# Two expert-mixed and binary convolutions on one core: raw padded images, a reordered opening, and GpSimd as adder of routing columns and of one expert

## The chip, the core and the metric

The kernel runs on one core of a Trainium2 chip. The metric is the device time of one execution in microseconds (us). The program is written engine by engine: TensorE multiplies, VectorE and ScalarE do the elementwise work, GpSimd (POOL in the profile) does small work and issues some transfers, SyncE issues the others. Each engine works through its own list in order, and the lists are tied together by semaphores.

## What is computed

The input x is 16 images of 128 channels by 32 by 32, in float32. Two residual layers follow each other:

```
x = x + silu(bn(sum_e route[b,e] * conv3x3(gn(x), w_experts[e])))   # 4 experts
x = x + conv3x3(gn(x), sign(W))
route[b,e] = sigmoid(mean_hw(gn(x)) @ w_route.T + b_route)
```

gn is a group norm over 32 groups of 4 channels, bn a scale and a shift per channel. As a convolution is linear, the kernel mixes the four expert kernels into one for each image before it convolves.

## The kernel before, in words

All 16 images lie in SBUF in one tensor `X`. An image i goes through these stages.

**Statistics of the first layer.** ScalarE computes the negative mean of each channel (`mean_in`) and the sum of squares (`var_in`). TensorE sums over the groups with small products (`group_mean`, `group_var`, or both in one as `group_stats`); ScalarE makes the variance (`variance`, `variances`), GpSimd raises it to the power -0.5 (`power`, L441), and ScalarE writes a bias (`bias`) and, for image 1 and later, the whole normalised plane `xn` with a border of zeros (`normalise`, L869). A chain c carries the first-layer statistics of image c and, from c = 3 on, also the second-layer statistics of image c - 3 (`LAG` = 3).

**Routing.** ScalarE scales the pooled deviation (`pooled_plane`), VectorE makes a column of four products per channel (`pool_routes`, L1143), TensorE sums these over the channels with a matrix of ones (`route_logits`, L528), ScalarE takes tanh and makes the four weights (`routing`, L875 and L877).

**Mixing.** ScalarE scales expert 0 into `U` (`mix`, L887); VectorE adds experts 1, 2 and 3, one instruction of 128x1152 each (`mix`, L1163), and makes the row combinations `UM` (`even_rows`, `kernel_rows`, L1172 to L1186).

**First convolution.** Image 0 is convolved directly, in nine taps and two halves (`direct_part`, L545), while everything else starts up. Images 1 to 15 use a transform over rows: VectorE makes six points per tile of four rows from `xn` (`all_rows` L1194, `inner_rows` L1203, `transform_minus`, `transform_plus`, `transform_ends`), TensorE multiplies each point by three column taps (`minus_points`, `plus_points`, `end_points`, all through L555), VectorE turns the products back (`inverse_sums`, `inverse_inner`, `inverse_outer`), and ScalarE applies the SiLU (L915).

**Residual and second layer.** GpSimd issues an accumulating transfer that adds y to the image (`residual`, L445). ScalarE takes the second variance (`var_mid`, L753) and writes the normalised plane twice, as float16 `hi` (L930) and float32 `hn` (L937); VectorE writes the rest `lo` (L1285). TensorE convolves hi and lo with the signs, 18 products each (`sign_half`, L590). ScalarE evacuates PSUM (`evacuate`, L969) and GpSimd issues a second accumulating transfer into the output (`add_output`, L450). SyncE loads all images ahead and stores each image once its residual is in it.

**The order of the work** is written out by hand, one list per engine. The loop over t on TensorE (L693) works on the points of image t and the signs of image t - 1. On GpSimd it is (L471):

```
for t in range(1, B + 1):
    power(t + LAG - 1)
    if 0 <= t - 2 < B - LATE:
        add_output(t - 2)
    if ND <= t < B and t not in DVE_RESIDUAL:
        residual(t)
```

On ScalarE each turn of the loop (L1009) runs: mid variance of image t - 1, variances of chain c = t + 2, minus copy, evacuation, bias, hi, pooled column, hn, normalised plane of image c, SiLU of image t, mean of image c + 1, routing and mix of image c, variance of image c + 1. On VectorE (L1432) it runs: transform of image t + 1, first mix, inverse of image t, pooled column of image t + 2, lo of image t - 1, two more mixes and the point kernels of image t + 1. TensorE's `route_logits(c)` stands between hi and lo of the signs.

In the opening VectorE also takes the statistics of images 0 and 1 (`part_stats`, `aggregate`, `columns`), between the twelve partial mixes of image 0.

Of the kernel before, what the change touches and what calls it, by code (L numbers as in the profile page):

```python
# [33 lines left out]

# [20 lines left out]
RING = 3  # L56
QUARTERS = 4
# [8 lines left out]
def build(nc, x, w_experts, w_sign, params, out):  # L66
# [5 lines left out]
    with ExitStack() as ctx:  # L72
# [9 lines left out]
        X = sb("X", [C, B * HW])  # L82
# [4 lines left out]
        xn = [sb(f"xn{p}", [C, PH, W]) for p in range(RING)]  # L87
# [40 lines left out]
        parts = {i: sb(f"parts{i}", [C, n, 6]) for i, n in ((0, QUARTERS), (1, 2))}  # L128
        agg = {i: sb(f"agg{i}", [C, 2]) for i in (0, 1)}
# [24 lines left out]
        zr = sb("zr", [C, B])  # L154
        pooled = sb("pooled", [C, B, E])
        th = sb("th", [C, B, E])
# [45 lines left out]
        logits_ready = sem("logits_ready")  # L202
        th_ready = sem("th_ready")
# [5 lines left out]
        xn_ready = sem("xn_ready")  # L209
        xn_top_ready = sem("xn_top_ready")  # L210
# [45 lines left out]
        def img(i):  # L256
            return X[:, i * HW:(i + 1) * HW]

# [18 lines left out]
        def mixes_before(t):  # L277

            return len(DIRECT_PARTS) * (E - 1) * min(t, ND) + (E - 1) * rank(t)
# [152 lines left out]
        def _(pool):  # L432
# [25 lines left out]
            for p in range(RING):  # L458
                g.memset(xn[p][:, 0:PH:PH - 1, :], 0.0).then_inc(zeroed, 1)
# [11 lines left out]
            for t in range(1, B + 1):  # L471
                power(t + LAG - 1)
                if 0 <= t - 2 < B - LATE:
                    add_output(t - 2)
                if ND <= t < B and t not in DVE_RESIDUAL:
                    residual(t)

        @block.tensor
        def _(pe):
# [10 lines left out]
            def wait_bank(c):  # L490

                if c > 2:
                    wait(pe, nbias_mid_ready, c - LAG)
                    pe.wait_ge(nbias_in_ready, min(c, B))
                    pe.wait_ge(dev_ready, min(c, B) - 1)
                    pe.wait_ge(th_ready, min(c, B))
# [10 lines left out]
            def group_var(c):  # L507
# [22 lines left out]
            def direct_part(i, part, half, some=slice(None)):  # L530
# [12 lines left out]
                for kx in taps[some]:  # L543
# [3 lines left out]
                             xn[i % RING][:, r0 + ky:r1 + ky, c0 + kx - 1:c1 + kx - 1],  # L547
# [20 lines left out]
            def plus_points(t):  # L568
                r = rank(t)
                pe.wait_ge(v_ready, 5 * r + 4)  # L570
                wait(pe, sums_ready, 2 * r)
                for j, k in enumerate((P1, P2)):
                    pe.wait_ge(kernel_ready, 4 * r + k + 1)
                    mm = point(t, pa, j, k, UM[t % 2][:, k, :])
                mm.then_inc(m_ready, 1)
# [106 lines left out]
            route_logits(1)  # L682
            direct_part(0, 2, 0, slice(1, 3))
            direct_part(0, 2, 1, slice(0, 2))
            group_mean(2)
            direct_part(0, 2, 1, slice(2, 3))
            direct_part(0, 3, 0, slice(0, 1))
            group_var(2)
            direct_part(0, 3, 0, slice(1, 3))
            direct_part(0, 3, 1)  # L690
            route_logits(2)

            for t in range(1, B + 1):  # L693
                c = t + LAG - 1
                if t < B:
# [31 lines left out]
        def _(act):  # L727
# [132 lines left out]
            def normalise(i):  # L860
                if i - RING >= ND:
                    act.wait_ge(v_ready, 5 * (rank(i - RING) + 1))
                elif i - RING >= 0:
                    act.wait_ge(direct_ready, 2 * (i - RING + 1))
                normalise_rows(i, 0, H)

            def normalise_rows(i, first, last):
                act.wait_ge(nbias_in_ready, i + 1)
                activation(xn[i % RING][:, 1 + first:1 + last, :],  # L869
# [3 lines left out]
            def routing(i):  # L873
                act.wait_ge(logits_ready, i + 1)
                activation(th[:, i, :], logits(i), ACT.Tanh, scale=0.5).then_inc(th_ready, 1)  # L875
                act.wait_ge(th_ready, i + 1)
                activation(route[:, i, :], th[:, i, :], ACT.Copy, bias=0.5, scale=0.5).then_inc(route_ready, 1)  # L877

            def mix(i):
# [60 lines left out]
            def last_hi():  # L940
# [8 lines left out]
                activation(last_rest(hi), xn[1][:, LAST_ROWS:H + 1, :], ACT.Copy,  # L949
# [25 lines left out]
            act.wait_ge(zeroed, 5 + RING)  # L975
# [4 lines left out]
            mix_first_part(0, 1)  # L980
            mix_first_part(0, 2)
            deviations(1)
            mix_first_part(0, 3)
            variance(1)
            bias(1, IN)
            pooled_plane(1)
            normalise(1)
            routing(1)
            mix(1)
            mean_in(2)  # L990
            var_in(2)
            deviations(2)
            sign_weights()
            variance(2)
            mean_in(3)
            bias(2, IN)
            pooled_plane(2)
            normalise(2)
            var_in(3)
            silu(0)  # L1000
            mean_mid(0)
            routing(2)
            mix(2)
# [5 lines left out]
            for t in range(1, B):  # L1009
                c = t + LAG - 1  # L1010
                if t > 1:
                    var_mid(t - 1)
                    add_variance(c, MID)
                variances(c)
# [13 lines left out]
                if c < B:  # L1028
                    normalise(c)
# [6 lines left out]
                if c < B:  # L1036
                    routing(c)
                    mix(c)
# [4 lines left out]
                if c + 1 < B:  # L1043
                    add_variance(c + 1, IN)
            last_mean()
# [8 lines left out]
        def _(dve):  # L1054
# [24 lines left out]
            def bn_scales():  # L1079
# [3 lines left out]
                v.tensor_scalar(bn_tiles[:], bn_full[:], INVERSE_SCALE / ACT_SCALE, None, ALU.mult) \  # L1083
# [48 lines left out]
            def top_rows():  # L1132
                dve.wait_ge(nbias_in_ready, 1)
                dve.wait_ge(zeroed, 4 + RING)
                last = H // 2 + 1
                v.tensor_scalar(xn[0][:, 1:1 + last, :], img(0).rearrange("p (h w) -> p h w", h=H)[:, 0:last, :],
# [19 lines left out]
            def mix(i, e):  # L1156
                if i < ND or i >= B:
                    return
                if e == 1:
                    dve.wait_ge(mix_first, firsts_before(i) + 1)  # L1160
                else:
                    dve.wait_ge(mixed, mixes_before(i) + e - 1)
# [26 lines left out]
            def all_rows(i):  # L1189

                if i < ND or i >= B:
                    return
                dve.wait_ge(xn_ready, i + 1)
                v.scalar_tensor_tensor(out=flat3(e_rows[:]), in0=flat(xn[i % RING][:, 0:H, :]), scalar=-4.0,  # L1194
                                       in1=flat(xn[i % RING][:, 2:2 + H, :]), op0=ALU.mult, op1=ALU.add) \
                 .then_inc(e_ready, 1)

            def inner_rows(i):
# [3 lines left out]
                rows = lambda first: xn[i % RING][:, first:first + H, :].rearrange("p (t k) w -> p t (k w)", k=TROWS)  # L1202
# [14 lines left out]
            def transform_plus(i):  # L1217
                if i < ND or i >= B:
                    return
                vi = V[i % 2]  # L1220
                v.tensor_tensor(vi[:, :, P1, :], e_rows[:, :, 2, :], e_rows[:, :, 1, :], ALU.add) \
                 .then_inc(v_ready, 1)
# [83 lines left out]
            def centre_last():  # L1306
# [6 lines left out]
                v.tensor_scalar(xn[1][:, 1:1 + H, :], img(i).rearrange("p (h w) -> p h w", h=H), last_gm[:, 0:1], None,  # L1313
                                ALU.add).then_inc(centred, 1)

            def last_rows_of_points():
# [3 lines left out]
                v.scalar_tensor_tensor(out=flat3(e_rows[:, 0:LAST_TILES]), in0=flat(xn[1][:, 0:n, :]), scalar=-4.0,  # L1320
                                       in1=flat(xn[1][:, 2:2 + n, :]), op0=ALU.mult, op1=ALU.add) \
                 .then_inc(last_e_ready, 1)
                rows = lambda first: xn[1][:, first:first + n, :].rearrange("p (t k) w -> p t (k w)", k=TROWS)
# [164 lines left out]
```

## Time and profile before

| | us |
|---|---|
| median of three runs (273.0 to 273.46) | 273.15 |
| the profiled execution, device time | 273.31 |
| its span, first to last instruction | 271.5 |
| TensorE busy | 264.0 |
| VectorE busy | 255.3 |
| ScalarE busy | 219.6 |
| GpSimd busy | 43.5 |

The span is what the profiler saw, the device time has 1.8 us more around it. [...]

### The profile page before, as it was taken

The numbers are of one execution on the slowest core, as the hardware profiler recorded it, in microseconds if no ns is written. First come the engines' busy times: TensorE is split into PE (matmuls) and PEld (weight loads), VectorE is DVE, ScalarE is ACT, GpSimd is POOL, SyncE is SP. The second block draws the span as 40 slices with busy tenths as digits, with TensorE's granted clock in tenths as the row PEclk, the third lists the DMA queues.
The fourth block names the chain that finished last, engine by engine and source line by source line (L and its number), as shares of the span: only waits on it lengthen the run. The fifth ranks groups of instructions, "written<-read, shape, count | busy, mean of one in ns | idle before, by whom it ended". The sixth has DMA issues, their size and how long they took to land.

```text
span 271.5 us, 4138 instructions
## 1 busy us (share of the span) xinstructions
PE 264.0 (97%) x1339; PEld 183.0 (67%) x1339; DVE 255.3 (94%) x466; ACT 219.6 (81%) x450; POOL 43.5 (16%) x63
## 2 busy tenths in 40 slices
PE   8899999999999999999999999999999999999993
PEld 8544856758485766859586675848576685858663
DVE  5899999999999999999999999999999999995985
ACT  2489988998979798897979799897979895735870
POOL 3011020312112021212112021211202121210110
PEclk9999999999999999999999999999999999999999
DMA  7998836453726545261735545271645536272507
GB/s 215 417 374 304 303 140 154 62 115 72 141 80 96 138 78 154 34 123 78 126 109 77 154 63 121 69 138 77 100 135 77 154 38 121 81 134 97 77 2 155
DMA packets 10245, 35.20 MB, mean 130 GB/s; under 512 B 1264, under 2 KB 1904, under 8 KB 10224
## 3 DMA queue, kind: packets, MB, share of 16 engines
q0 software_dynamic: 4176, 15.21, 33.3%
q1 hardware_dynamic: 5616, 19.34, 18.7%
q10 hardware_dynamic: 432, 0.39, 0.4%
q8 instruction: 11, 0.18, 0.3%
q14 instruction: 10, 0.08, 0.1%
HBM read 11.34 MB, written 16.25 MB: 102 GB/s over the span
## 4 chain that ended last, share of the span: by engine, by line
PE 87%; DVE 8%; ACT 2%; issue 1%; POOL 1%; DVEq 0%; POOLq 0%
PE pc L590 40%; PE pb L555 14%; PE pa L555 14%; PE pe_ L555 13%; DVE U L1163 3%; PE pd L484 2%; PE pd L545 1%; POOL rstd L441 1%; PE ps L524 1%; PE ps L528 1%; DVE e_rows L1194 0%; ACT xn L869 0%; DVE lo L1285 0%; DVE U L1153 0%; DVE even L1172 0%
## 5 line engine op out<-in xcount | busy, mean ns | idle before, releaser
L1163 DVE SCALAR_TENSOR_TENSOR U<-we,route,U 128x1152 f32<-128x1152 f32 x45 | 63.6, 1412 | 0.6
L590 PE MATMUL pc<-lo,ws 128*128 128x496 f16 (+3 forms) x270 | 62.0, 375 | 0.0
L590 PE MATMUL pc<-hi,ws 128*128 128x496 f16 (+3 forms) x270 | 59.8, 375 | 0.5 <-ACT hi L930 0.5
L590 PEld LDWEIGHTS pc<-hi,ws 128*128 128x128 f16 x270 | 26.4, 98 | 30.0 <-issue 0.9
L590 PEld LDWEIGHTS pc<-lo,ws 128*128 128x128 f16 x270 | 27.7, 106 | 26.3
L555 PE MATMUL pb<-V,UM 128*128 128x256 f32 (+1 forms) x180 | 40.6, 375 | 0.6 <-DVE UM L1183 0.6
L555 PE MATMUL pe_<-V,U 128*128 128x256 f32 (+1 forms) x180 | 40.6, 375 | 0.0
L555 PE MATMUL pa<-V,UM 128*128 128x256 f32 (+1 forms) x180 | 40.5, 374 | 0.0
L555 PEld LDWEIGHTS pb<-V,UM 128*128 128x128 f32 x180 | 34.0, 190 | 5.9 <-issue 1.1
L441 POOL TENSOR_TENSOR rstd<-ve,nhalf 128x2 f32<-128x2 f32 (+1 forms) x19 | 15.4, 811 | 139.6 <-ACT ve L845 116.1
L555 PEld LDWEIGHTS pe_<-V,U 128*128 128x128 f32 x180 | 34.1, 190 | 3.8
L555 PEld LDWEIGHTS pa<-V,UM 128*128 128x128 f32 x180 | 34.1, 190 | 3.5
L753 ACT ACTIVATE junk_mid<-X,stats 128x1024 f32<-128x1024 f32 x15 | 17.2, 1148 | 7.2 <-DMA X<-y 5.9
L445 POOL DMA_DIRECT2D X<-y x14 | 12.4, 883 | 59.8 <-ACT y L915 59.8
L930 ACT ACTIVATE hi<-X,nbias,rstd 128x1024 f16<-128x1024 f32 (+2 forms) x16 | 18.9, 1187 | 0.5
L887 ACT ACTIVATE U<-we,route 128x1152 f32<-128x1152 f32 x15 | 18.9, 1258 | 0.5
L869 ACT ACTIVATE xn<-X,nbias,rstd 128x1024 f32<-128x1024 f32 (+1 forms) x16 | 19.2, 1200 | 0.0
L1194 DVE SCALAR_TENSOR_TENSOR e_rows<-xn 128x1024 f32<-128x1024 f32 x15 | 18.2, 1217 | 0.3 <-ACT xn L869 0.3
L937 ACT ACTIVATE hn<-X,nbias,rstd 128x1024 f32<-128x1024 f32 x15 | 18.4, 1229 | 0.0
L915 ACT ACTIVATE y<-y,bn_shift,bn_tiles 128x1024 f32<-128x1024 f32 x14 | 17.2, 1229 | 1.3 <-DVE y L1264 1.3
L1285 DVE TENSOR_TENSOR lo<-hn,hi 128x1024 f16<-128x1024 f32 x15 | 18.2, 1215 | 0.0
L839 ACT ACTIVATE gdev<-ps,base 128x2 f32<-128x2 f32 (+1 forms) x15 | 3.9, 262 | 16.3 <-PE ps L524 16.2
(165 smaller groups left out, 408.8 us busy)
## 6 DMA issues: line engine op xcount, KB each, us to landing
X<-x SPq DMA_DIRECT2D x15, 512.0 KB, 5.3
out<-X SPq DMA_DIRECT2D x15, 512.0 KB, 2.6
out<-ev POOLq DMA_DIRECT2D x15, 512.0 KB, 5.5
X<-y POOLq DMA_DIRECT2D x14, 512.0 KB, 4.5
we<-w_experts SPq DMA_DIRECT2D x2, 768.0 KB, 8.4
ws_raw<-w_sign SPq DMA_DIRECT2D x1, 576.0 KB, 10.8
we<-w_experts SPq DMA_DIRECT2D x1, 512.0 KB, 6.4
out<-X SPq DMA_DIRECT2D x1, 384.0 KB, 2.8
```

The source lines that it names most:

```text
L441: g.tensor_tensor(rstd[:, c, a:b], ve[:, c, a:b], nhalf[:, a:b], ALU.pow).then_inc(rstd_ready, 1)
L555: mm = mm_(bank[:, :, j, c0:c1], tap_weights(weights, kx), V[t % 2][:, :, k, c0 + kx - 1:c1 + kx - 1], start=(n == 0), stop=(n == K - 1))
L590: mm = mm_(rows[:, r0 - first // W:r1 - first // W, c0:c1], ws[:, tap * C:(tap + 1) * C], plane((hi, lo)[part], i)[:, r0 + ky - 1:r1 + ky ...
L753: activation(junk["mid"][:], img(i), ACT.Square, bias=nm(c, MID), accum_out=var[:, c, MID:MID + 1]).then_inc(var_mid_ready, 1)
L869: activation(xn[i % RING][:, 1 + first:1 + last, :], img(i).rearrange("p (h w) -> p h w", h=H)[:, first:last, :], ACT.Identity, bias=nbias ...
L887: activation(nine(U[i % RING]), expert(0), ACT.Copy, scale=route[:, i, 0:1]).then_inc(mix_first, 1)
L915: activation(flat3(y[i % 2][:]), flat3(y[i % 2][:]), ACT.Silu, bias=bn_shift[:, 0:1], scale=bn_tiles[:, 0:1], accum_out=ysum[:, i:i + 1]). ...
L930: activation(plane(hi, i)[:, first:last, :], img(i).rearrange("p (h w) -> p h w", h=H)[:, first:last, :], ACT.Identity, bias=nbias[:, c, M ...
L937: activation(hn[:], img(i), ACT.Identity, bias=nbias[:, c, MID:MID + 1], scale=rstd[:, c, MID:MID + 1]).then_inc(hn_ready, 1)
L1163: v.scalar_tensor_tensor(out=nine(U[i % RING]), in0=expert(e), scalar=route[:, i, e:e + 1], in1=nine(U[i % RING]), op0=ALU.mult, op1=ALU.a ...
L1194: v.scalar_tensor_tensor(out=flat3(e_rows[:]), in0=flat(xn[i % RING][:, 0:H, :]), scalar=-4.0, in1=flat(xn[i % RING][:, 2:2 + H, :]), op0= ...
L1285: v.tensor_tensor(lo[i % 2][:, 0:HW], hn[:], hi[i % 2][:, 0:HW], ALU.subtract).then_inc(lo_ready, 1)
```

## The change

**Raw padded images.** Each image gets a row above and below it in `X`. The transform of images 1 to 15 reads the raw image; `pads` writes the group mean into the border rows and `centring` two copies of it, of which one corrects the point P1. The scale 1/sigma moves into the route weights, and `normalise` and `bias(.., IN)` go for these images. `xn` remains for image 0 and for the last image.

**Opening.** Image 1's statistics move from VectorE to ScalarE, between the partial mixes of image 0; several ScalarE and TensorE steps change places, the variance products of images 1 and 2 also wait for the centre, and the plus points are issued in two halves with the first full `group_stats` between them.

**Sum of the routing columns.** For images 3 to 15 TensorE's `route_logits` goes; GpSimd sums the columns with `partition_all_reduce`, as the last step of its turn. ScalarE's `routing` and `mix` go to the end of its turn.

**Second expert.** For images 3 to 15 ScalarE scales expert 1 into a buffer `scaled`, GpSimd adds it to `U`, and VectorE mixes experts 2 and 3 alone.

```diff
-        X = sb("X", [C, B * HW])
+        X = sb("X", [C, B, PH, W])
...
+            def add_scaled(i):
+                pool.wait_ge(mix_first, firsts_before(i) + 1)
+                pool.wait_ge(scaled_ready, i - SCALED_FROM + 1)
+                u = flat(U[i % RING][:])
+                g.tensor_tensor(u, u, scaled[:], ALU.add).then_inc(scaled_added, 1)
+
+            def sum_pooled(c):
+                pool.wait_ge(pooled_ready, c + 1)
+                g.partition_all_reduce(pooled_sum[:, c, :], pooled[:, c, :], channels=C, reduce_op=bass.bass_isa.ReduceOp.add) \
+                 .then_inc(pooled_sum_ready, 1)
...
             for t in range(1, B + 1):
                 power(t + LAG - 1)
+                if SCALED_FROM <= t + 1 < B:
+                    add_scaled(t + 1)
                 if 0 <= t - 2 < B - LATE:
                     add_output(t - 2)
                 if ND <= t < B and t not in DVE_RESIDUAL:
                     residual(t)
+                if t + LAG - 1 < B:
+                    sum_pooled(t + LAG - 1)
...
                 else:
                     pe.wait_ge(spread_ready, columns_to(c))
+                    if c < LAG:
+                        pe.wait_ge(centre_ready, 2 * c)
...
-                    plus_points(t)
+                    plus_point(t, 0)
                     if t == 1:
                         group_stats(c)
+                    plus_point(t, 1)
                     end_points(t)
...
                     sign_half(t - 1, 0, 1)
-                    if c < B:
-                        route_logits(c)
                     sign_half(t - 1, 1, 0)
...
+            def centring(i):
+
+                if in_one(i):
+                    act.wait_ge(gvar_ready, i + 1)
+                else:
+                    act.wait_ge(gnm_ready, gnm_chain(i))
+                for n, factor in enumerate((1.0, P1_SUM)):
+                    activation(centre[:, i, n:n + 1], gnm(i, IN), ACT.Copy, scale=-factor).then_inc(centre_ready, 1)
+
+            def pads(i):
+                act.wait_ge(centre_ready, 2 * i)
+                activation(X[:, i, 0:PH:PH - 1, :], ones[:, 0:2 * W].rearrange("p (a w) -> p a w", a=2), ACT.Copy,
+                           scale=centre[:, i, 0:1]).then_inc(pads_ready, 1)
...
             def routing(i):
-                act.wait_ge(logits_ready, i + 1)
-                activation(th[:, i, :], logits(i), ACT.Tanh, scale=0.5).then_inc(th_ready, 1)
+                if i < LAG:
+                    act.wait_ge(logits_ready, i + 1)
+                else:
+                    act.wait_ge(pooled_sum_ready, i - LAG + 1)
+                activation(th[:, i, :], logits(i) if i < LAG else pooled_sum[:, i, :], ACT.Tanh, scale=0.5).then_inc(th_ready, 1)
                 act.wait_ge(th_ready, i + 1)
...
+            def scale_second(i):
+
+                wait(act, scaled_added, i - SCALED_FROM)
+                activation(scaled[:].rearrange("p (g n) -> p g n", n=C), expert(1), ACT.Copy,
+                           scale=route[:, i, 1:2]).then_inc(scaled_ready, 1)
...
                     var_mid(t - 1)
                     add_variance(c, MID)
+                if SCALED_FROM <= t + 1 < B:
+                    scale_second(t + 1)
                 variances(c)
...
                 deviation(c)
+                if c < B:
+                    centring(c)
+                    pads(c)
                 bias(c, MID)
                 split_hi(t - 1)
                 if c < B:
-                    bias(c, IN)
                     pooled_plane(c)
                 split_hn(t - 1)
...
-                if c < B:
-                    normalise(c)
                 if t > 1:
                     silu(t)
...
-                if c < B:
-                    routing(c)
-                    mix(c)
                 if c + 1 < B:
                     var_in(c + 1)
...
                     add_variance(c + 1, IN)
+                if c < B:
+                    routing(c)
+                    mix(c)
```

## Rows read from the trace of the kernel before

**Rows 1.** The page: the span, and each engine's busy time.

```profile
span 271.5 us, 4138 instructions
PE 264.0 (97%) x1339; PEld 183.0 (67%) x1339; DVE 255.3 (94%) x466; ACT 219.6 (81%) x450; POOL 43.5 (16%) x63
```

**Rows 2.** The chain of waits in order of time: start, length, engine and line.

```profile
122.04 2.54 PE pb L555 x12
...
133.80 0.12 PE ps L528 x2
...
137.54 2.54 PE pb L555 x12
...
233.09 0.12 PE ps L524 x2
```

**Rows 3.** Busy time by stretch: length, PE, PEld, DVE, ACT, POOL, clock, DMA share, GB/s.

```profile
137.50:153.00 15.50, 15.50 (x78) 10.81 (x77) 15.21 (x27) 13.83 (x29) 2.51 (x3) 1.00 0.49 103
```

**Rows 4.** Who waited for whom, TensorE: us in total, times, longest.

```profile
PE pb L555 <- DVE UM L1183: 0.6, 2, 0.3
PE pc L590 <- ACT hi L930: 0.5, 1, 0.5
```

**Rows 5.** Instructions in order of time, ScalarE, 131 to 147 us: start, length.

```profile
131.24 1.23 ACT L915 ACTIVATE y<-y,bn_shift,bn_tiles 128x1024 f32<-128x1024 f32 x1
...
133.95 0.17 ACT L875 ACTIVATE th<-ps 128x4 f32<-128x4 f32 x1
...
135.56 1.13 ACT L739 ACTIVATE junk_var<-X,stats 128x1024 f32<-128x1024 f32 x1
...
137.43 1.15 ACT L753 ACTIVATE junk_mid<-X,stats 128x1024 f32<-128x1024 f32 x1
...
138.76 0.29 ACT L812 ACTIVATE stats<-dev,var 128x1 f32<-128x1 f32 x1
140.23 0.26 ACT L839 ACTIVATE gdev<-ps,base 128x2 f32<-128x2 f32 x1 [1.18 <-PE ps L524]
...
141.16 0.60 ACT L904 ACTIVATE minus<-pb 128x512 f32<-128x512 f32 x1
...
143.00 1.24 ACT L930 ACTIVATE hi<-X,nbias,rstd 128x1024 f16<-128x1024 f32 x1
...
144.48 1.23 ACT L937 ACTIVATE hn<-X,nbias,rstd 128x1024 f32<-128x1024 f32 x1
145.61 1.23 ACT L869 ACTIVATE xn<-X,nbias,rstd 128x1024 f32<-128x1024 f32 x1
```

**Rows 6.** Groups of instructions by line, VectorE's mixes: busy time, mean ns, idle before.

```profile
L1163 DVE SCALAR_TENSOR_TENSOR U<-we,route,U 128x1152 f32<-128x1152 f32 x45 | 63.6, 1412 | 0.6
```

**Rows 7.** Instructions in order of time, GpSimd: start, length, idle before and releaser.

```profile
1.06 0.10 POOL L455 MEMSET epsilon<- 128x1 f32 x1
1.19 0.49 POOL L456 IOTA gdist<- 128x128 int32 x1
...
7.12 0.55 POOL L441 TENSOR_TENSOR rstd<-ve,nhalf 128x1 f32<-128x1 f32 x1 [1.19 <-DVE ve L1123]
...
39.69 1.05 POOL L445 DMA_DIRECT2D X<-y  x1 [4.86 <-ACT y L915]
48.34 1.37 POOL L441 TENSOR_TENSOR rstd<-ve,nhalf 128x2 f32<-128x2 f32 x1 [7.60 <-ACT ve L845]
...
132.86 0.87 POOL L445 DMA_DIRECT2D X<-y  x1 [4.23 <-ACT y L915]
```

**Rows 8.** DMA issues: count, KB each, median us from issue to landing.

```profile
X<-x SPq DMA_DIRECT2D x15, 512.0 KB, 5.3
...
we<-w_experts SPq DMA_DIRECT2D x2, 768.0 KB, 8.4
ws_raw<-w_sign SPq DMA_DIRECT2D x1, 576.0 KB, 10.8
...
prm<-params SPq DMA_DIRECT2D x1, 6.0 KB, 2.9
```

More of the change, by code:

```diff
@@ L56 @@
 RING = 3
+SCALED_FROM = 3
 QUARTERS = 4
@@ L86, in build @@
         even = sb("even", [C, 2, KCO])
-        xn = [sb(f"xn{p}", [C, PH, W]) for p in range(RING)]
+        xn = sb("xn", [C, PH, W])
         e_rows = sb("e_rows", [C, TILES, TROWS, W])
@@ L154, in build @@
         zr = sb("zr", [C, B])
+        centre = sb("centre", [C, B, 2])
+        scaled = sb("scaled", [C, K * KCO])
         pooled = sb("pooled", [C, B, E])
+        pooled_sum = sb("pooled_sum", [C, B, E])
         th = sb("th", [C, B, E])
@@ L277, in mixes_before, with first_mix @@
         def mixes_before(t):
-            return len(DIRECT_PARTS) * (E - 1) * min(t, ND) + (E - 1) * rank(t)
+            return len(DIRECT_PARTS) * (E - 1) * min(t, ND) + sum(E - first_mix(i) for i in range(ND, t))
+        def first_mix(i):
+            return 2 if i >= SCALED_FROM else 1
         def firsts_before(t):
@@ L457, in _ @@
              .then_inc(gdist_ready, 1)
-            for p in range(RING):
-                g.memset(xn[p][:, 0:PH:PH - 1, :], 0.0).then_inc(zeroed, 1)
+            g.memset(xn[:, 0:PH:PH - 1, :], 0.0).then_inc(zeroed, 1)
             g.memset(epsilon[:, 1:2], GN_EPS / LAST_SCALE ** 2).then_inc(zeroed, 1)
@@ L566, in minus_points, with plus_point @@
                 mm.then_inc(m_ready, 1)
-            def plus_points(t):
+            def plus_point(t, j):
                 r = rank(t)
+                k = (P1, P2)[j]
                 pe.wait_ge(v_ready, 5 * r + 4)
                 wait(pe, sums_ready, 2 * r)
[L572 to L575, printed above, removed]
+                pe.wait_ge(kernel_ready, 4 * r + k + 1)
+                mm = point(t, pa, j, k, UM[t % 2][:, k, :])
+                if j == 1:
+                    mm.then_inc(m_ready, 1)
             def end_points(t):
@@ L980, in _ @@
             mix_first_part(0, 1)
+            mean_in(1)
             mix_first_part(0, 2)
+            var_in(1)
+            mix_first_part(0, 3)
             deviations(1)
-            mix_first_part(0, 3)
+            centring(1)
+            pads(1)
             variance(1)
-            bias(1, IN)
+            mean_in(2)
             pooled_plane(1)
-            normalise(1)
+            var_in(2)
             routing(1)
             mix(1)
-            mean_in(2)
-            var_in(2)
             deviations(2)
-            sign_weights()
+            centring(2)
+            pads(2)
             variance(2)
             mean_in(3)
-            bias(2, IN)
             pooled_plane(2)
-            normalise(2)
             var_in(3)
+            routing(2)
+            mix(2)
+            sign_weights()
             silu(0)
             mean_mid(0)
-            routing(2)
-            mix(2)
             squares(LAG)
@@ L1201, in inner_rows @@
                     return
-                rows = lambda first: xn[i % RING][:, first:first + H, :].rearrange("p (t k) w -> p t (k w)", k=TROWS)
+                rows = lambda first: X[:, i, first:first + H, :].rearrange("p (t k) w -> p t (k w)", k=TROWS)
                 v.tensor_tensor(f_rows[:].rearrange("p t k w -> p t (k w)"), rows(2)[:, :, W:3 * W],
@@ L1220, in transform_plus @@
                 vi = V[i % 2]
-                v.tensor_tensor(vi[:, :, P1, :], e_rows[:, :, 2, :], e_rows[:, :, 1, :], ALU.add) \
-                 .then_inc(v_ready, 1)
+                v.scalar_tensor_tensor(out=vi[:, :, P1, :], in0=e_rows[:, :, 2, :], scalar=centre[:, i, 1:2],
+                                       in1=e_rows[:, :, 1, :], op0=ALU.add, op1=ALU.add).then_inc(v_ready, 1)
                 v.scalar_tensor_tensor(out=vi[:, :, P2, :], in0=f_rows[:, :, 0, :], scalar=2.0,
@@ L1407, in _ @@
                     mix_part(part, x)
-            part_stats(1, 1)
-            aggregate(1)
-            columns(1)
+            bn_factor()
+            bn_scales()
+            bn_offset()
             for x in (1, 2, 3):
                 mix_part(2, x)
-            bn_factor()
-            mix_part(3, 1)
-            bn_scales()
-            mix_part(3, 2)
+            for x in (1, 2, 3):
+                mix_part(3, x)
             pool_routes(1)
-            mix_part(3, 3)
-            bn_offset()
             all_rows(1)
@@ L1442, in _ @@
                 transform_ends(t + 1)
-                if t > 1:
-                    mix(t + 1, 1)
+                mix(t + 1, 1)
                 inverse_sums(t)
```

88 lines of the change are left out of this document (47 added, 41 removed).

## The prediction

> **What bounds the kernel now.** I read the busy shares first: TensorE 97%, VectorE 94%, ScalarE 81%, GpSimd 16% [rows 1]. A share is an average, so next came the chain of waits in order of time. From the first points of one image to those of the next it holds nothing but TensorE work, 137.54 - 122.04 = 15.50 us [rows 2], and the table by stretch has TensorE busy 15.50 of 15.50 us and VectorE 15.21 [rows 3]. In the steady part nothing but TensorE work counts, while VectorE has 0.3 us to spare per image. TensorE waits only in the opening: 0.6 us for the point kernels of images 1 and 2, 0.5 us for the first hi plane [rows 4]. Last I followed one image through ScalarE and GpSimd, because the change puts a GpSimd result into ScalarE's queue.
>
> **The sum.** It is made against the profiled execution: 271.5 us of span and 1.8 us around it, 273.31 us, which is 0.16 above the median of the three runs.
>
> **Raw images.** ScalarE loses the normalised plane and its bias (a full plane costs about 1.13 us from start to start, as the hn plane does [rows 5]) and gains two copies of the centre and one pad write, three short instructions of which I count 0.6 us together. The scale moves into the route, the mean into the pads and the P1 transform, whose instruction keeps its shape. None of this is on TensorE's path in the steady part.
>
> **Head.** VectorE loses image 1's statistics, ScalarE gains them between the first mixes; the variance product of image 1 now also waits for the centre, with TensorE queued behind it. I take the two against each other: 0.5 us later there (the two centre copies and a share of the statistics in front of it), up to 1.1 us of the waits [rows 4] gone. Splitting the plus points lets the statistics product of chain 3 in earlier. Together a gain of 0.6 us, bounds a loss of 0.5 and a gain of 1.1.
>
> **Logits.** The product that leaves TensorE takes 0.12 us per image [rows 2], 13 times: 1.5 us less.
>
> **Second expert.** ScalarE gains a plane-sized scaling for each of 13 images, VectorE loses one mix of 1.41 us [rows 6], GpSimd gains an add of 128x1152. No row shows a GpSimd add of that size. From below it is VectorE's 1.41 us for the same shape; from above the iota, 0.49 us for 128 columns, hence 4.4 us for 1152 [rows 7]. I take 2.6, between them. It stands behind the power on GpSimd and ahead of the two accumulating transfers; at this value it ends before the SiLU that the second transfer waits for, so it costs nothing on the path.
>
> **The sum on GpSimd.** This term decides. The instruction itself has no row. Its nearest is the power, 0.55 us undisturbed [rows 7]; I take 0.75. But the compiled program matters too. [...] 
>
> Now one period, from the end of a sum, by start-to-start times [rows 5]:
> - Route and first mix 135.56 - 133.95 = 1.6; the mid variance 138.76 - 137.43 = 1.3 and 0.3 for adding it. The statistics product on TensorE can start at 3.4 us, counting the gaps.
> - Scaling the second expert (1.2, as the first mix) covers that product; the variances take 1.0 (140.23 to 141.16 and the end of the last). GpSimd can take the power at 5.3 us, if the reload is over.
> - From L904 to hi 143.00 - 141.16 = 1.85, of which the bias ahead of hi is 0.3, and 0.6 more for centre and pads: the bias at 7.4, hi at 7.7. From hi to hn 1.48, less the input bias that goes, 0.15, and hn 145.61 - 144.48 = 1.13: the SiLU at 10.2.
> - From the SiLU's start to the residual's issue 132.86 - 131.24 = 1.6, the issue 0.9 [rows 5, 7]. The queue is free at 12.7.
> - Reload 7.4, sum 0.75: 20.85. The reload back and the power end at 7.4 + 0.75 = 8.15, past the bias at 7.4, which adds 0.75.
>
> The period is 21.6 us instead of 15.5: GpSimd's queue is a loop through ScalarE, and TensorE, about 15.4 us of work, stands idle for some 6 us per image. ScalarE's wait for the sum holds mix, mid variance and statistics behind it; TensorE waits at the statistics product.
>
> Sum: the first residual issue ends at 39.69 + 1.05 = 40.7 [rows 7]; the first sum ends 8.15 later, at 48.9; 12 periods of 21.55 give 307.5 for the last one. Before, the statistics product of chain 16 starts at 233.09 [rows 2] and 38.4 us follow to the end; it now starts 3.45 after that sum, and one reload back still adds 0.75: 307.5 + 3.45 + 38.4 + 0.75 = 350.1, with the 1.8 us around it 352. The 1.5 us off TensorE are swallowed. With 5.3 us per reload the period is 18.7 and the time 315; with 8.4 it is 23.55 and 378; with 2.9, 284; with 10.8, 440. TensorE's clock is granted in full in these stretches [rows 3], but it never stands still for 6 us in them, so a lower clock behind each gap is possible and unpriced: it pushes upward.
>
> **Rivals.**
> [...]
> 2. No exchange, but the add holds VectorE off. The power takes 0.55 us where VectorE waits and 1.37 beside its back-to-back work [rows 7], so the two do get in each other's way. VectorE would have 15.2 - 1.4 + 2.6 = 16.4 us per image against 15.5, 0.9 us over, 13 times, less the 2.1 above: 283 us; with the add at 4.4 it is 306. Against it: in the steady part the add falls where VectorE waits for TensorE and then reads PSUM. [...]
> 3. The change does less than it says: gains and losses cancel within 0.5 us, 273.3. For it speaks that all but the logits is off TensorE's path; against it, that TensorE's queue does become shorter.
>
> **How the numbers follow.** The exchange 0.84, rival 1 0.11, rival 2 0.03, rival 3 0.02. About 0.2% (0.5 us) is what a measurement of this kernel can tell from no change. Slower is the exchange and rival 2, 0.87; faster 0.11; same 0.02. The likeliest case's own range is 310 to 410: below it a reload of under 5 us, above it one of over 9.6. It holds nearly all of that case, about 8 in 10 over all; the other cases lie outside.
>
> **What would show it.** Right: power and sum on GpSimd about 7 us apart from their neighbours with no work between, a period near 21 us, tanh waiting for the sum for several microseconds each image, TensorE at some 75%, VectorE's two mixes still 1.4 us each, no logits product after the third. Each step by itself: the wait of the tanh gives the reload ahead of the sum, a wait of the bias for the power the one behind it. Wrong: sum and power close behind their neighbours, TensorE still gapless at 15.4 us (rival 1), or VectorE gapless with mixes or row transforms stretched (rival 2).

## The result and the profile after

| | before | after |
|---|---|---|
| median of the runs, us | 273.3 (273.0 to 273.72, 4 runs) | 360.56 (360.23 to 361.11, 4 runs) |
| span of the profiled execution, us | 271.5 | 358.4 |

The changed kernel is slower: 1.3191 times the kernel before, 95% interval 1.3174 to 1.3208. That is 87.3 us, or 6.7 for each of the 13 images whose routing column GpSimd sums. The page of the changed kernel:

```profile
span 358.4 us, 4225 instructions
PE 293.2 (82%) x1313; PEld 198.3 (55%) x1313; DVE 240.2 (67%) x448; ACT 229.6 (64%) x482; POOL 89.3 (25%) x87
...
PEclk9999978989789896998969989699896998969998
...
PE 69%; issue 17%; DVE 10%; DMA 3%; SPq 1%; ACT 0%; DVEq 0%; ACTq 0%
```

No engine is near its limit any more: TensorE falls from 97% [rows 1] to 82%, and 17% of the chain that ended last is "issue", time in which an engine waited for nothing that the profile can show. The granted clock, 1.000 over the execution before, now has dips (PEclk, in tenths; 0.902 on average).

Who waited for whom in the changed kernel (total, times, longest):

```profile
DVE sums L1299 <- PE pa L586: 103.8, 13, 8.6
POOL pooled_sum L470 <- issue: 78.9, 13, 6.5
ACT th L916 <- POOL pooled_sum L470: 68.2, 13, 7.6
...
PE ps L555 <- issue: 55.7, 14, 4.4
...
POOL rstd L456 <- issue: 34.0, 5, 7.0
ACT y L967 <- DVE y L1325: 24.8, 13, 2.8
```

GpSimd stands still 13 times ahead of the sum, 78.9 / 13 = 6.07 us each, and about as long ahead of the power that follows (6.8 us in the five cases that are put down to "issue" alone). ScalarE waits for the sum 13 times, TensorE then 55.7 us at the statistics product. GpSimd in order of time (start, length, idle before and releaser), the first sum, one period, and the last sum:

```profile
46.95 0.65 POOL L470 PARTITION_ALL_REDUCE pooled_sum<-pooled  x1 [5.82 <-issue]
...
150.39 0.87 POOL L460 DMA_DIRECT2D X<-y  x1 [2.63 <-ACT y L967]
157.51 0.78 POOL L470 PARTITION_ALL_REDUCE pooled_sum<-pooled  x1 [6.25 <-issue]
165.00 0.73 POOL L456 TENSOR_TENSOR rstd<-ve,nhalf 128x2 f32<-128x2 f32 x1 [6.71 <-issue]
165.72 2.62 POOL L466 TENSOR_TENSOR U<-U,scaled 128x1152 f32<-128x1152 f32 x1
...
171.97 0.87 POOL L460 DMA_DIRECT2D X<-y  x1 [2.64 <-ACT y L967]
...
312.08 1.16 POOL L470 PARTITION_ALL_REDUCE pooled_sum<-pooled  x1 [5.88 <-issue]
```

The residual's issue ends at 151.26, the sum at 158.29, the next residual's issue at 172.84: 7.03 + 14.55 = 21.58 us for this period, where the kernel before needed 15.50 [rows 2]. From the end of the first sum (47.60) to that of the last (313.24) are 12 periods of 22.14 us on average.

The same period on ScalarE:

```profile
158.32 0.20 ACT L916 ACTIVATE th<-pooled_sum 128x4 f32<-128x4 f32 x1 [5.08 <-POOL pooled_sum L470]
...
165.78 0.24 ACT L882 ACTIVATE nbias<-ps,rstd 128x1 f32<-128x1 f32 x1
...
170.33 1.24 ACT L967 ACTIVATE y<-y,bn_shift,bn_tiles 128x1024 f32<-128x1024 f32 x1 [1.71 <-DVE y L1325]
```

The SiLU (L967) waits 1.71 us for VectorE's y, which the prediction does not have. Two things keep y late. The first shows in the chain of waits and the table by stretch (length, PE, PEld, DVE, ACT, POOL, clock, DMA share, GB/s) of this period:

```profile
157.72 4.24 issue
...
162.94 3.76 PE pa L586 x12
```

```profile
157.72:161.96 4.24, 0.00 (x0) 0.03 (x1) 1.60 (x4) 3.48 (x7) 0.57 (x1) 0.99 0.07 30
161.96:166.50 4.54, 4.54 (x15) 3.88 (x16) 0.00 (x0) 4.41 (x13) 1.50 (x2) 0.63 0.00 0
166.50:169.10 2.60, 2.60 (x14) 2.23 (x14) 2.29 (x5) 2.12 (x3) 2.60 (x2) 1.00 0.00 0
```

TensorE does nothing for 4.24 us. In the 4.54 us behind it the granted clock is 0.63 on average: 0.50 from 161.96 to 165.00, 0.71 in the half microsecond after that, and 1.00 from 165.50 on. The twelve plus points take 3.76 us on the chain; twelve points take 2.54 before [rows 2], at a clock of 1.00 [rows 3]. The second is GpSimd's addition, which ends at 168.34: the first outer row (VectorE, 128x256) starts beside it at 168.02, takes 0.60 us and ends 0.28 us behind it. By form, VectorE's rows of the inverse have 654 ns for it and 416 for its twin right behind.

```profile
168.02 0.60 DVE L1305 SCALAR_TENSOR_TENSOR outer<-sums 128x256 f32<-128x256 f32 x1
...
L1305 DVE SCALAR_TENSOR_TENSOR outer<-sums 128x256 f32<-128x256 f32 x15 | 9.8, 654 | 0.0
L1308 DVE SCALAR_TENSOR_TENSOR outer<-diffs 128x256 f32<-128x256 f32 x15 | 6.2, 416 | 0.0
```

### The profile page after: what moved, and what is told of

It reads as the page before. It is cut to its first block, busy times and chain, and to the rows that moved or that the text cites. A ratio compares the mean times of both kernels' runs of the same rounds, so it can differ in the third digit from the quotient of the medians.

```text
span 358.4 us, 4225 instructions
## 1 busy us (share of the span) xinstructions
PE 293.2 (82%) x1313; PEld 198.3 (55%) x1313; DVE 240.2 (67%) x448; ACT 229.6 (64%) x482; POOL 89.3 (25%) x87
## 2 busy tenths in 40 slices
DMA packets 10246, 35.21 MB, mean 98 GB/s; under 512 B 1264, under 2 KB 1904, under 8 KB 10224
## 4 chain that ended last, share of the span: by engine, by line
PE 69%; issue 17%; DVE 10%; DMA 3%; SPq 1%; ACT 0%; DVEq 0%; ACTq 0%
PE pc L622 28%; PE pa L586 17%; PE pb L586 11%; PE pe_ L586 7%; PE pd L576 3%; DMA we<-w_experts 3%; PE ps L555 2%; DVE U L1223 2%; DVE lo L1346 2%; DVE outer L1305 1%; DVE y L1325 1%; DVE sums L1299 1%; DVE diffs L1300 1%; DVE outer L1308 0%; DVE y L1317 0%
## 5 line engine op out<-in xcount | busy, mean ns | idle before, releaser
L1299 DVE TENSOR_TENSOR sums<-pa,minus 128x512 f32<-128x512 f32 x15 | 10.4, 691 | 103.8 <-PE pa L586 103.8
L622 PE MATMUL pc<-lo,ws 128*128 128x496 f16 (+3 forms) x270 | 64.7, 385 | 1.8 <-DVE lo L1346 1.8
L586 PE MATMUL pa<-V,UM 128*128 128x256 f32 (+1 forms) x180 | 63.8, 529 | 0.0
L586 PEld LDWEIGHTS pa<-V,UM 128*128 128x128 f32 x180 | 51.8, 288 | 10.3
L555 PE MATMUL ps<-stats,gmat 128*128 128x4 f32 (+1 forms) x30 | 7.7, 327 | 55.7 <-issue 55.7
L916 ACT ACTIVATE th<-pooled_sum 128x4 f32<-128x4 f32 x13 | 2.7, 205 | 68.2 <-POOL pooled_sum L470 68.2
L1223 DVE SCALAR_TENSOR_TENSOR U<-we,route,U 128x1152 f32<-128x1152 f32 x32 | 45.1, 1410 | 0.0
L622 PEld LDWEIGHTS pc<-hi,ws 128*128 128x128 f16 x270 | 26.4, 98 | 29.3
L555 PEld LDWEIGHTS ps<-stats,gmat 128*128 128x128 f32 x30 | 7.0, 287 | 60.8 <-issue 60.8
L466 POOL TENSOR_TENSOR U<-U,scaled 128x1152 f32<-128x1152 f32 x13 | 34.1, 2620 | 0.0
L967 ACT ACTIVATE y<-y,bn_shift,bn_tiles 128x1024 f32<-128x1024 f32 x14 | 17.4, 1240 | 24.8 <-DVE y L1325 24.8
L470 POOL PARTITION_ALL_REDUCE pooled_sum<-pooled x13 | 11.9, 918 | 78.9 <-issue 78.9
```

What stands on the lines that cost most here:

```text
L466: g.tensor_tensor(u, u, scaled[:], ALU.add).then_inc(scaled_added, 1)
L470: g.partition_all_reduce(pooled_sum[:, c, :], pooled[:, c, :], channels=C, reduce_op=bass.bass_isa.ReduceOp.add) \
L555: mm_(gstats(c, 0, 4, step), gmat[:], stats[:, c, 0:4:step], start=True, stop=True).then_inc(gvar_ready, 1)
L586: mm = mm_(bank[:, :, j, c0:c1], tap_weights(weights, kx), V[t % 2][:, :, k, c0 + kx - 1:c1 + kx - 1], start=(n == 0), stop=(n == K - 1))
L622: mm = mm_(rows[:, r0 - first // W:r1 - first // W, c0:c1], ws[:, tap * C:(tap + 1) * C], plane((hi, lo)[part], i)[:, r0 + ky - 1:r1 + ky ...
L967: activation(flat3(y[i % 2][:]), flat3(y[i % 2][:]), ACT.Silu, bias=bn_shift[:, 0:1], scale=bn_tiles[:, 0:1], accum_out=ysum[:, i:i + 1]). ...
```

## Experiments

All are edits of the changed kernel, whose median is the 360.56 us above; it was not run again beside them. The kernel before was, with 273.2 to 273.3 beside every one of them.

### Is it the sum, its place, or its kind?

**The logits back on TensorE**, everything else of the change kept:

```diff
-                if t + LAG - 1 < B:
-                    sum_pooled(t + LAG - 1)
...
+                    if c < B:
+                        route_logits(c)
...
-                activation(th[:, i, :], logits(i) if i < LAG else pooled_sum[:, i, :], ACT.Tanh, scale=0.5).then_inc(th_ready, 1)
+                activation(th[:, i, :], logits(i), ACT.Tanh, scale=0.5).then_inc(th_ready, 1)
```

> The changed kernel with the routing sums given back to TensorE for images 3 to 15 (its 128x4 product between hi and lo, the wait for the tanh in front of the statistics product) and no sum on GpSimd; raw images, reordered opening and the shared second expert stay. Theory A (GpSimd exchanges code twice per image, and the exchange lies in a loop through ScalarE): no gap of 5.8 to 7 us left on GpSimd, a period of 15.5 us, 271 to 274 us. Theory B (the add of 2.62 us on GpSimd and the scaling of expert 1 on ScalarE make the loop long): most of the 87 us stays, over 330 us.

Measured: 275.48 us (275.2 to 276.7), ratio 1.0086 (1.0065 to 1.0108), clock 1.00. Of the 87.3 us, 85.1 hang on the sum. The rest of the change is no gain either: it loses 2.2 us against the kernel before, and the 275.48 lies outside the 271 to 274 expected.

**Another instruction in the sum's place**, a tensor_tensor as the power and the addition are:

```diff
-                g.partition_all_reduce(pooled_sum[:, c, :], pooled[:, c, :], channels=C, reduce_op=bass.bass_isa.ReduceOp.add) \
+                g.tensor_tensor(pooled_sum[:, c, :], pooled[:, c, :], pooled[:, c, :], ALU.add) \
```

> The changed kernel with partition_all_reduce replaced by a tensor_tensor add of the pooled columns to themselves: same place in GpSimd's queue, same waits, same readers, but no sum over the channels, so the routes are other numbers. Theory A (code exchange): the add needs the code that is loaded, so the gaps ahead of it and ahead of the power go, TensorE is gapless at 15.4 us per image, 270 to 273 us, some 1.5 us under the kernel with the product on TensorE. Theory B (the place in the queue, behind the residual's transfer, is what costs): ScalarE still waits about 5 us per image for it, over 340 us.

Measured: 275.49 us (275.35 to 275.98), ratio 1.0080 (1.0062 to 1.0098). GpSimd in order of time:

```profile
149.17 0.87 POOL L460 DMA_DIRECT2D X<-y  x1 [2.79 <-ACT y L967]
149.75 1.72 POOL L470 TENSOR_TENSOR pooled_sum<-pooled 128x4 f32<-128x4 f32 x1
157.74 0.94 POOL L456 TENSOR_TENSOR rstd<-ve,nhalf 128x2 f32<-128x2 f32 x1 [6.27 <-ACT ve L876]
```

It starts without a pause, and the power behind it waits only for ScalarE's ve. So neither the place in the queue nor ScalarE's wait for GpSimd costs anything that shows; the kind of instruction does. TensorE has no logits product here and the time is that of the run before, above the 270 to 273 expected: the 1.5 us are swallowed.

**Twice the exchanges per image**, by a second, unused sum and a small addition ahead of the real one (into two tiles of their own):

```diff
+                g.partition_all_reduce(spare[:, c, :], pooled[:, c, :], channels=C, reduce_op=bass.bass_isa.ReduceOp.add)
+                g.tensor_tensor(spare_add[:, c, :], nhalf[:], nhalf[:], ALU.add)
```

> The changed kernel with the suspected cost doubled: ahead of each sum GpSimd also does a second partition_all_reduce of the same column into an unread tile and a 128x2 tensor_tensor add, so four exchanges per image instead of two. Theory A: two more gaps of 6.2 to 7 us and about 1.5 us of instructions per image, 13 times, 180 to 200 us more, 540 to 560 us. If the gaps are waits for data or for the transfer in flight instead: the added instructions cost their own 1.5 us, 375 to 385 us.

Measured, one run: 539.18 us, 178.6 more than the changed kernel, or 13.7 per image, and 0.8 under the range expected.

```profile
225.51 1.02 POOL L472 PARTITION_ALL_REDUCE spare<-pooled  x1 [6.02 <-issue]
233.70 0.18 POOL L473 TENSOR_TENSOR spare_add<-nhalf 128x2 f32<-128x2 f32 x1 [7.16 <-issue]
239.88 0.44 POOL L474 PARTITION_ALL_REDUCE pooled_sum<-pooled  x1 [6.00 <-issue]
```

**The sum kept, but nobody reads it** (the routing takes TensorE's product again, as in the first run, and `sum_pooled` stays):

```diff
+                    if c < B:
+                        route_logits(c)
...
-                activation(th[:, i, :], logits(i) if i < LAG else pooled_sum[:, i, :], ACT.Tanh, scale=0.5).then_inc(th_ready, 1)
+                activation(th[:, i, :], logits(i), ACT.Tanh, scale=0.5).then_inc(th_ready, 1)
```

> The changed kernel with the routes taken from TensorE's product again while GpSimd still does the sums, which nobody reads. ScalarE no longer waits for the sum; GpSimd's queue with its two exchanges stays ahead of each power. Theory A with the loop through GpSimd's own queue: sum, exchange, power, bias, hi, hn, SiLU, residual, exchange add up to 19.8 us, 336 to 342 us. If ScalarE's wait for the sum is the whole loss: 275 to 280 us.

Measured, one run: 335.01 us, 1 under the range expected. Waits, and GpSimd in order of time:

```profile
ACT nbias L885 <- POOL rstd L456: 51.6, 15, 4.8
...
PE pc L623 <- ACT hi L982: 39.7, 13, 4.4
```

```profile
139.92 0.87 POOL L460 DMA_DIRECT2D X<-y  x1 [0.82 <-ACT y L967]
147.02 0.65 POOL L470 PARTITION_ALL_REDUCE pooled_sum<-pooled  x1 [6.24 <-issue]
155.39 0.73 POOL L456 TENSOR_TENSOR rstd<-ve,nhalf 128x2 f32<-128x2 f32 x1 [7.72 <-issue]
...
160.53 0.87 POOL L460 DMA_DIRECT2D X<-y  x1 [0.82 <-ACT y L967]
```

The two gaps in GpSimd's queue (6.24 and 7.72 us here) alone make a period of 20.61 us: now the power is late, with it bias and hi. The wait for the sum is only where the gaps happened to show in the changed kernel; without it 61.7 of the 87.3 us remain.

### What keeps y late?

**No second expert on GpSimd**, the sum kept (VectorE mixes three experts again):

```diff
-SCALED_FROM = 3
+SCALED_FROM = B
```

> The changed kernel with VectorE mixing three experts for all images: no scaling of expert 1 on ScalarE, no add on GpSimd; the sum on GpSimd stays. Theory A: the power still needs other code than the sum, 13 pairs of exchanges remain, 353 to 358 us. Theory B (the add and the scaling are what costs): 280 to 300 us.

Measured: 358.05 us (356.91 to 359.23), 2.5 less. The outer row is back at 415 ns, yet the SiLU still waits for y as before:

```profile
ACT y L967 <- DVE y L1325: 24.5, 13, 3.0
```

**TensorE kept at work in the gap**, 60 dummy products ahead of the statistics product, so that its clock stays up:

```diff
+                        if t < B - 1:
+                            pe.wait_ge(silu_ready, 1)
+                            warm(60)
```

> The changed kernel with 60 products of 128x128 of ones into an unused bank, in TensorE's gap ahead of the statistics product, for images 2 to 14. They take 3.3 us of a gap of 4.4 us and compute nothing that is read. Theory: the lower granted clock after the gap stretches the six products of P1 and P2 from 2.54 to about 3.95 us, the rows of y come 1.4 us later and ScalarE's SiLU waits 1.7 us for them; with the clock held the period falls from 21.6 to about 20.2 us, 342 to 345 us. If the clock is off the loop: 359 to 362 us.

Measured: 357.19 us (356.11 to 358.39), 3.4 less, not the 15.6 to 18.6 expected. The clock is 0.999 and the plus points are back at 375 ns each. But VectorE, now earlier, runs into the addition. VectorE and GpSimd in order of time:

```profile
165.94 2.73 DVE L1308 SCALAR_TENSOR_TENSOR outer<-sums 128x256 f32<-128x256 f32 x1
168.59 0.41 DVE L1311 SCALAR_TENSOR_TENSOR outer<-diffs 128x256 f32<-128x256 f32 x1
```

```profile
165.76 2.62 POOL L466 TENSOR_TENSOR U<-U,scaled 128x1152 f32<-128x1152 f32 x1
```

A row of 0.41 us takes 2.73, until 0.29 us after the addition ends at 168.38. So the two causes stand side by side, and taking away one only shows the other.

**Both taken away**, the two edits above together:

```diff
-SCALED_FROM = 3
+SCALED_FROM = B
...
+                            warm(60)
```

> The same as e3, and with the 60 products of e4 in TensorE's gap. In e4 they kept the clock at full speed, but the rows of y came no earlier, because outer stood 2.7 us behind GpSimd's add. Theory D: clock and add hold the same rows, and either alone is enough to keep them late; with both gone the SiLU starts right after hn, 1.5 to 1.7 us earlier per image, 335 to 342 us. If the rows of y are not in the loop: as e3, 353 to 358 us.

Measured: 331.23 us (329.73 to 333.19), 29.3 less than the changed kernel, 2.25 per image, where the two alone gave 2.5 and 3.4 in all; it is 3.8 under the range expected. The SiLU's wait for y, and GpSimd in order of time:

```profile
ACT y L970 <- DVE y L1328: 0.2, 1, 0.2
```

```profile
140.70 0.87 POOL L460 DMA_DIRECT2D X<-y  x1 [3.40 <-ACT y L970]
147.57 0.86 POOL L470 PARTITION_ALL_REDUCE pooled_sum<-pooled  x1 [6.00 <-issue]
155.37 0.73 POOL L456 TENSOR_TENSOR rstd<-ve,nhalf 128x2 f32<-128x2 f32 x1 [6.94 <-ACT ev L1024]
...
160.52 0.87 POOL L460 DMA_DIRECT2D X<-y  x1 [3.40 <-ACT y L970]
```

From the end of a sum, 148.43, to the end of the residual's issue, 161.39, this kernel has 12.96 us. The edit takes away ScalarE's scaling of expert 1 too, 1.24 us, but that is not where the gain lies: the bias follows the end of the sum by 7.71 us here and by 7.49 in the changed kernel, as it now waits 0.54 us for the power.

### The 2.2 us that are left without the sum

With the logits on TensorE the period is 15.73 us instead of 15.50. Its chain of waits:

```profile
134.40 3.78 PE pc L621 x17
...
143.70 0.69 DVE sums L1297
144.39 0.60 DVE diffs L1298
144.99 0.82 DVE outer L1303
145.81 0.33 DVE outer L1306
...
147.60 1.33 DVE U L1221
148.94 1.15 DVE lo L1344
...
150.13 3.78 PE pc L621 x17
```

The outer row stands behind GpSimd's addition again, 0.82 us against 0.33 for its twin, and the mix of expert 2, lo and TensorE's lo products follow from it. Was the cause VectorE's order, with lo now behind a mix?

**Lo ahead of that mix**, on top of the first run's edit:

```diff
-                mix(t + 1, 2)
                 low_part(t - 1)
+                mix(t + 1, 2)
```

> The kernel with the routing product on TensorE (as in e1), and VectorE's lo of image t - 1 ahead of the mix of expert 2, where the changed kernel has it behind. Theory C: what e1 still loses against the kernel before (2.2 us) is the late lo, since VectorE has one more mix of 1.41 us ahead of it and its outer rows wait for GpSimd's add (0.82 instead of 0.41 us): then the period falls from 15.7 to 15.5 us and the time to 272.5 to 273.2 us. Rival: the loss lies in the opening or in what ScalarE gained, then 275 to 276 us.

Measured: 277.22 us (276.92 to 278.39), ratio 1.0157 (1.0133 to 1.0181). The theory that the order makes the loss fell: the time grew, past the rival's range too. TensorE now waits at the next image's points, whose kernels VectorE makes behind lo and both mixes, and the outer row takes 1302 ns on average:

```profile
PEld pb L585 <- issue: 6.8, 15, 0.5
```

**Logits on TensorE and no second expert on GpSimd**, and the same **with lo ahead of the second mix**: what is left is the raw images, the opening and the order of VectorE's work. The first run's edit and

```diff
-SCALED_FROM = 3
+SCALED_FROM = B
```

and in the second of them also

```diff
-                mix(t + 1, 2)
                 low_part(t - 1)
+                mix(t + 1, 2)
```

> This is the kernel with the logits back on TensorE, and without the second expert's scaling and GpSimd's addition: only the raw padded images, the new order of the opening and the new place of the inverse transform are left. Theory D (what is left of the loss, +2.2 us, is GpSimd's addition standing ahead of the outer row, since the mix taken away stood in VectorE's waiting time): the period goes back to 15.5 us and the time to 272.5 to 273.5 us. Rival (the loss lies in the order of VectorE's work, or in the first transform's longer instruction): 274.5 to 276 us, with the period still at 15.6 or more.

> As the run with raw images and the new opening alone, with the low part of the scores ahead of the second mix, the order that the kernel before has. Theory D: 272.5 to 273.5 us as well, the period 15.5 us, and the opening of the new kernel is then at most 0.4 us ahead of the old one. Rival (the order of VectorE's work matters, since the low part comes late behind two mixes): this run is at least 1 us faster than the one without the low part moved.

Measured: 273.1 us (272.8 to 274.05), ratio 0.9994 (0.9983 to 1.0006), and 273.35 us (272.67 to 274.35), ratio 0.9997 (0.9982 to 1.0012). The period is 15.50 in both, the outer row 416 ns. So the 2.2 us belong to the second expert's part, and the raw images and the opening give nothing that can be measured. The points of image 2 begin at 43.70 us in one of these profiles and at 44.74 in the other, against 44.19 in the kernel before: between the two the opening moves by more than the 0.6 us of gain that was forecast.

**The addition kept, the mix of expert 2 back in VectorE's waiting time**, ahead of the inverse, with the first run's edit, lo ahead of the last mix and GpSimd's addition behind the mix of expert 2:

```diff
-                mix(t + 1, 1)
+                mix(t + 1, first_mix(t + 1))
                 inverse_sums(t)
...
-                mix(t + 1, 2)
+                if first_mix(t + 1) == 1:
+                    mix(t + 1, 2)
```

> As the run with the logits on TensorE and the low part moved ahead, with GpSimd's addition kept, but VectorE's mix of expert 2 stands ahead of the inverse transform, in its waiting time, and GpSimd adds the scaled expert 1 behind it; the last mix follows the low part. Theory D: from the first instruction of the inverse to the end of the point kernels VectorE has one mix less (1.41 us) and at most the addition's hold more (about 1.4 us), so the period is 15.5 to 15.55 us and the time 272.5 to 274 us. Rival (any addition on GpSimd in this loop costs the 0.2 to 0.4 us per image seen before, wherever the mix stands): 275.5 to 277.5 us.

Measured: 277.22 us (276.42 to 277.8), ratio 1.0137 (1.0110 to 1.0164): a miss of the theory on record, inside the rival's range. The outer row by form, and TensorE's weight loads in order of time:

```profile
L1303 DVE SCALAR_TENSOR_TENSOR outer<-sums 128x256 f32<-128x256 f32 x15 | 20.5, 1369 | 0.0
```

```profile
141.56 0.30 PEld L554 LDWEIGHTS ps<-stats,gmat 128*128 128x128 f32 x2 [0.35 <-issue]
```

The row is held longer still, and a mix less behind the plus points bought nothing. TensorE waits at the statistics product now, for ScalarE. What fits this kernel is a loop beside TensorE's: power, addition, the outer row that is held until the addition ends, y, SiLU, ScalarE's list up to the mid variance, statistics product, power. In the first run the chain shows another, through VectorE's mix and lo, and with lo first TensorE waits at the points. What the four kernels with the addition and without the sum share is the held row (0.8 to 1.4 us on average) and a period of 15.7 to 15.9 us; the two without have 0.42 and 15.50. The runs without the addition lack ScalarE's scaling as well. That it is the addition is read from the first run's chain, where the row's 0.5 us too much stand and no step of ScalarE does, and was not tried by itself; neither were the loops. No run beat the kernel before.

## Why the prediction was right, and where its terms were off

The likeliest case came about: a gap ahead of each sum, 6.07 us on average, and one of 6.7 to 7.6 us ahead of the power behind it, near the 7.4 put on a reload, and a loop through GpSimd and ScalarE that leaves TensorE idle. The time of 360.56 us is 8.6 above the 352 predicted, inside the range. That is closer than its terms were, and in part luck.

| term, us | predicted | measured in the changed kernel |
|---|---|---|
| one reload (measured: one gap) and the sum | 8.15 | 7.03 |
| end of a sum to the end of the residual's issue | 12.7 + 0.75 | 14.55 |
| period | 21.55 | 21.58 here, 22.14 on average |
| end of the first sum | 48.9 | 47.6 |
| end of the last sum | 307.5 | 313.2 |
| from there to the end of the span | 42.6 | 45.2 |

- **"It costs nothing on the path"**, said of the addition, is the step that failed. Its length was right (2.6 taken, 2.62 measured), but it was only asked whether it ends before the SiLU, and not whether VectorE can work beside it. Rival 2 had this mechanism, at 0.9 us per image; without the sum the second expert's part costs about 2.2 us over 13 images, 0.17 each. The reason given against that rival holds in part: sums and diffs, which read PSUM, run beside the addition undisturbed, at 0.69 and 0.60 us on the chain (sums takes 685 to 693 ns in all 15 turns of the changed kernel and 680 to 693 before), and only the first row behind them, whose two inputs lie in SBUF, stands still, 2.73 us instead of 0.41 with the clock held. That the place of the inputs makes the difference fits this and was not tried by itself. The power's two lengths, given as a sign that the two engines get in each other's way, belong to two shapes: 128x2 takes 0.73 us undisturbed in the changed kernel, so 1.37 is 0.64 too much, not 0.82.
- Clock and addition together make y 1.71 us late, and 2.25 us per image come back when both go. In the period shown the bias follows the sum's end by 7.49 us, close to the 7.4 that ScalarE's work alone was given, so the 0.75 put on the second reload hardly shows (the bias waits 9.5 us for the power in the whole execution, 4.5 of them at once), and the late y stands in its place: 14.55 against 13.45. That this error (+1.1) and that of the gap ahead of the sum (-1.1) cancel is luck. The average period and the tail are the 8.3 us between the spans, 350.1 and 358.4: -1.3 in the beginning, 7.0 in 12 periods, 2.6 in the tail. The terms of the period add up to 21.60, not the 21.55 that was carried on, which is 0.6 of the 7.0.
- Without clock drop and second expert, the working of the period holds: 12.96 us measured against 13.45.
- **The opening's** 0.6 us did not come: the ratio without the sum and the second expert's part is 0.9994, its lower end 0.9983, and 0.6 us would be 0.9978.
- **The logits'** 1.5 us were swallowed, as said. VectorE's mix of 1.41 us bought nothing; its mixes kept their 1.41 us.

## What to carry to other kernels

Before work goes to an engine that looks idle, ask what it runs next to: on GpSimd a tensor_tensor and a partition_all_reduce in turn cost 6 to 7.6 us at each change here, for a sum of 0.6 to 1.2 us, and no busy share shows it. A pause in the chain that is put down to "issue" on GpSimd is the place to look. Where two causes end at the same point, as a slow clock and a held row did here, take both away in one run: the runs that took one gave back 2.5 and 3.4 us, the run that took both 29.3.

## What had not been expected of the hardware

- GpSimd stood still for 6.07 us on average ahead of a sum of four columns, and for 6.84 to 7.62 ahead of a tensor_tensor behind a sum that waits for no other engine (the run with twice the exchanges), at each of 13 turns: the loop that alternates paid it both ways every time.
- Behind 4.24 us without work on TensorE the granted clock was 0.50 for 3.04 us, 0.63 on average over the next 4.54, and then 1.00 again. Products whose results nobody reads, put into the gap, kept it at 0.999.
- A 128x256 row of VectorE with two SBUF inputs stood 2.73 us beside an addition of GpSimd of 2.62 us; in the other direction, an addition of 128x4 on GpSimd (the second run) took 1.72 us and ended at 151.47, with a mix on VectorE that ran from 150.02 for 1.41.
